# Three raw places instead of four for the chunks of W1, a ring of ten split operands, and warm-ups on half the zeros

## The diff under test

The raw places for W1 fall from 4 to 3, and the ring grows from 9 to 10 operands. The point at which finished banks are added to the output stays seven operands behind. With a ring of ten, chunk 3 begins with operand 9, inside the loop that fills the ring before VectorE turns to the last x1; its sums are now formed in that loop. The warm-up matmuls read one zeroed column group, not two, and the memset clears half as much.

```diff
-    RAW1, RING, RING_EARLY = 4, 9, 6
+    RAW1, RING, RING_EARLY = 3, 10, 6
...
-    ADD_AHEAD = RING - 2
+    ADD_AHEAD = RING - 3
...
     for n in range(SUMMED_EARLY, len(chunks)):
-        at = max(chunk_operands[n][0] - 2, RING)
+        first = chunk_operands[n][0]
+        at = max(first - 2, RING) if first >= RING else first
...
-            dve.memset(x_part(1, KT - 2, KT).bitcast(F32), 0.0).then_inc(zeros_ready, 1)
+            dve.memset(x_part(1, KT - 1).bitcast(F32), 0.0).then_inc(zeros_ready, 1)
...
             for i in range(RING_EARLY, RING):
+                for n in sums_before.get(i, []):
+                    sum_w1(n)
                 w1_lo(i)
             x1_lo(PAIRS - 1)
...
-                mm = pe.matmul(warm[:], x_part(1, KT - 2)[:, 0:P], x_part(1, KT - 1), start=(i == 0),
+                mm = pe.matmul(warm[:], x_part(1, KT - 1)[:, 0:P], x_part(1, KT - 1), start=(i == 0),
                                stop=(i == WARM + FILL - 1))
```

## The computation

```python
def reference(x, id0, id1, W0, W1, b, A, B):        # x: (8, 512, 2048)
    x = x + einsum('bsi,boi->bso', x, W0[id0])      # W0: (8, 2048, 2048)
    h = einsum('bti,bir->btr', x, A[id1])           # rank 16
    return x + einsum('bti,oi->bto', x, W1) + b + einsum('btr,bro->bto', h, B[id1]) * 2.0
```

## Baseline

| what | value |
|---|---|
| median of 3 runs (lowest to highest) | 354.66 us (354.4 to 354.99) |
| profiled execution, its own time | 354.0 us |
| its span, slowest core (all cores) | 352.2 us (349.8 to 352.2) |
| TensorE matmul busy | 345.8 us, 98% |
| TensorE's only listed wait | 2.0 us, for the zeros of the warm-ups |
| VectorE / ScalarE / GpSimd busy | 223.9 / 137.8 / 38.5 us |
| TensorE's share of the chain that ended last | 98% |
| granted clock, cores 0 to 3 / 4 to 7 | 0.998 to 1.000 / 1.000 |
| DMA | 47.66 MB, mean 135 GB/s |

### One profiled run, no edit

How to read it: one execution, slowest core, us unless ns; L and a number is a source line. 1 busy time by engine, 2 the same in 40 slices (tenths; PEclk the granted TensorE clock), 3 DMA queues, 4 the chain that set the end, 5 groups by cost and what they waited for, 6 DMA issues and landing times.

```text
span 352.2 us, 4001 instructions; the slowest of 8 cores (349.8 to 352.2 us)
## 1 busy us (share of the span) xinstructions
PE 345.8 (98%) x1520; PEld 286.2 (81%) x1520; DVE 223.9 (64%) x335; ACT 137.8 (39%) x194; POOL 38.5 (11%) x39
## 2 busy tenths in 40 slices
PE   7999999999999999999999999999999999999995
PEld 6888888888888888888888888888888888888884
DVE  2554242282357777541389999986689988777452
ACT  2533323172143343321252355844427334744420
POOL 3442221212211222111000000000000000000000
PEclk9999999999999999999999999999999999999999
DMA  4889683323221314313352773734332899971056
GB/s 146 214 254 248 221 195 119 95 86 119 67 112 63 119 60 121 118 60 87 123 179 91 156 231 97 174 123 148 132 136 89 177 214 185 234 149 29 2 128 111
DMA packets 13635, 47.66 MB, mean 135 GB/s; under 512 B 1680, under 2 KB 2064, under 8 KB 13488
## 3 DMA queue, kind: packets, MB, share of 16 engines
q1 hardware_dynamic: 8832, 29.71, 33.4%
q0 software_dynamic: 4784, 17.70, 16.4%
HBM read 43.21 MB, written 4.19 MB: 135 GB/s over the span
## 4 chain that ended last, share of the span: by engine, by line
PE 98%; DVE 0%; issue 0%
PE bank L754 49%; PE bank L869 14%; PE bank L870 14%; PE bank L874 14%; PE bank L803 2%; PE bank L767 2%; PE bank L776 1%; DVE x_lo L688 0%; PE bank L855 0%; PE bank L854 0%; PE bank L853 0%; DVE c L651 0%
## 5 line engine op out<-in xcount | busy, mean ns | idle before, releaser
L754 PE MATMUL bank<-x_hi,w_hi 128*128 128x512 f32 x256 | 98.6, 389 | 0.0
L754 PE MATMUL bank<-x_lo,w_hi 128*128 128x512 f32 x256 | 98.6, 389 | 0.0
L754 PE MATMUL bank<-x_hi,w_lo 128*128 128x512 f32 x256 | 98.6, 389 | 0.0
L874 PE MATMUL bank<-w_lo,x_hi 128*128 128x512 f32 x221 | 86.0, 389 | 0.0
L870 PE MATMUL bank<-w_hi,x_lo 128*128 128x512 f32 x221 | 86.0, 389 | 0.0
L869 PE MATMUL bank<-w_hi,x_hi 128*128 128x512 f32 x221 | 86.0, 389 | 0.0
L484 ACT ACTIVATE w_hi<-w_raw 128x512 fp32r<-128x512 f32 x96 | 56.8, 628 | 61.9 <-PE bank L874 30.5
L563 DVE TENSOR_TENSOR w_lo<-w_raw,w_hi 128x1024 fp32r<-128x1024 f32 x28 | 34.2, 1223 | 61.4 <-ACT w_hi L459 61.3
L629 DVE TENSOR_TENSOR w_lo<-w_raw,w_hi 128x512 fp32r<-128x512 f32 x96 | 62.5, 685 | 16.9 <-ACT w_hi L484 16.9
L459 ACT ACTIVATE w_hi<-w_raw 128x1024 fp32r<-128x1024 f32 x28 | 29.6, 1058 | 81.1 <-PE bank L754 80.8
L754 PEld LDWEIGHTS bank<-x_hi,w_hi 128*128 128x128 f32 x256 | 48.0, 188 | 10.1
(11 more groups left out here) (56 smaller groups left out, 190.1 us busy)
## 6 DMA issues: line engine op xcount, KB each, us to landing
w_raw<-w1T SPq DMA_DIRECT2D x16, 768.0 KB, 5.2
w_raw<-w1T SPq DMA_DIRECT2D x16, 512.0 KB, 5.3
y<-c SPq DMA_DIRECT2D x15, 256.0 KB, 9.4
x_raw<-xT SPq DMA_DIRECT2D x5, 512.0 KB, 5.9
x_raw<-xT SPq DMA_DIRECT2D x4, 256.0 KB, 4.5
x_last<-xT SPq DMA_DIRECT2D x1, 512.0 KB, 5.9
w_raw<-w0T,index POOLq DMA_INDIRECT x28, 4.4
b_raw<-bias SPq DMA_DIRECT2D x1, 256.0 KB, 6.6
```

Source lines behind the costliest of these rows:

```text
L754: mm = pe.matmul(bank[:], w0_split[g % SLOTS0][w_part][:, place], x_part(x_low, k), start=(k == 0 and not w_part and not x_low), stop=(k = ...
L874: mm = pe.matmul(bank[:], x_hi, w_lo[:], start=False, stop=ends, skip_group_check=goes_on)
```

## Forecast, written ahead of the run

The prediction took TensorE, busy 98% of the span, as the bound and summed 354.7 + 3.7 (seam) + 0.3 (later, VectorE) - 0.4 (start) = 358.3 us. It gave 358.2 us, with a range of 356.2 to 360.4.

## Timing with the edit

Run time went up by 2.8%.

| | kernel before | kernel after |
|---|---|---|
| time | 354.71 us (354.4 to 354.99) | 363.56 and 366.01 us |
| ratio, 95% interval | 1 | 1.0284 (1.0242 to 1.0326) |
| spans of the cores, profiled | 349.8 to 352.2 us | 353.4 to 361.1 us on the six cores at 0.985 of the clock or more |
| VectorE's waits for chunks of W1, 190 to 345 us | 1.5 to 4.4 us a core | 15.6 to 22.4 us on those six cores |

The change makes the kernel slower by 2.84%, about 10.1 us.

The account below looks back on a forecast made before the run.

Parts of the forecast that it names:

- The landing of chunk 3: At the seam between the layers: chunk 3's load leaves at 193.68 us and lands 5.2 us later, at about 198.9.
- The step at the seam: Between the layers, late chunk 3 is summed and split before the last pair of x1; TensorE stalls by about 3.7 us.
- adds its full length: Whole kernel: TensorE is busy 98% of the span, so anything that holds it up costs exactly the hold's length.
- VectorE resumes about as late as TensorE does, so little is added: After the seam: little further loss; chunk 6 may arrive a little late while VectorE is catching up, about 0.3 us.
- TensorE's only wait: In the profile before the change: TensorE's one listed wait is for the warm-up zeros, so a deeper ring removes none.
- The start: At the kernel's start: the memset falls from 0.91 us to about half, moving the rest up by about 0.4 us.

## Review

### Why the prediction was wrong

The prediction said 358.2 us, in a range up to 360.4; the kernel took 1.0284 times the time before, about 364.8 us. The direction and the place were right. The landing of chunk 3 was sized too small, the half clock behind the wait was missing, and what VectorE's lateness costs TensorE was put at almost nothing.

**The main cause.** With three raw places each load of a chunk of W1 leaves one chunk later (that of chunk 3 at 193.33 us on core 6 instead of 184.35), and VectorE, which forms sums and splits from it, hands TensorE its operands and free banks late. This alone costs 2.0%: with four places, a ring of nine and the old order, and only the loads held back as three places hold them, the kernel took 1.0199 times as long (1.0159 to 1.0240). The ring of ten adds the rest: it draws operand 9, and so the late chunk 3, ahead of the last pair of x1. With the ring of nine and three places the kernel took 1.0166 times as long (1.0145 to 1.0187), so the ring of ten and what follows from it cost some 4 us more. That this is the order and not the tenth operand rests on the trace: with ten operands and x1 put back ahead of operand 9 the wait at the low-rank product was gone on every core, but that kernel's time (1.0094 to 1.0262) is too wide to price it.

**The step at the seam: right in mechanism, too small.** Chunk 3 has to wait until VectorE has formed S2, a sum, from chunk 0; the sums and the split of operand 9 stand ahead of x_hi and x_lo of the last pair, and TensorE waits before the last low-rank product. The prediction said 3.7 us; the trace shows 2.9 to 6.0 us by core. The term that was mis-sized is the landing, the time from a load's issue to its data. The prediction took 5.2 us for it, the profile's median over the whole run, but on core 6 chunk 3 was used 7.3 us after its load had left, with VectorE waiting for it. The rest of that chain took 6.2 us to the end of the last x_lo, as forecast, and TensorE came to its wait 0.7 us sooner, by the earlier start. Three loads of 768 KB leave within a few microseconds there, and that they land late was to be read in the trace of the kernel before: for loads issued from 192 to 203 us on core 6 it says

```profile
w_raw<-w1T SPq DMA_DIRECT2D x3, 768.0 KB, 10.2
```

as the median of the three, on other cores 7.4 to 10.6 us. Chunk 3 leaves first of its three and lands sooner than their median (9.2 us on core 6 in the kernel after), so this row doesn't give its size; it shows that 5.2 us doesn't hold there. The metric is the slowest core, so the late one counts, not the median.

**The step that was missing: the clock.** The prediction said that what holds TensorE up "adds its full length", and charged no more. In the trace the granted clock falls to 0.50 in the wait (1.2 GHz instead of 2.4) and stays there for some microseconds of work: 0.93 + 1.63 = 2.6 us on core 6, all but some 0.2 of it half clock. Two runs show that idling does it. When the kernel before got nothing but a 4.9 us hold of TensorE at that place, it took 1.0243 times as long, 8.6 us more, with half clock behind the hold on all cores; when the idle time of the kernel after was filled with products of zeros, the clock stayed at 1.00 through the seam on all cores. The Trainium skill, "TensorE: Matmul & The Clock Gate", Part 1, has it that an idle array falls back to 1.2 GHz and that activity releases it. This trace agrees, with 0.50 behind the wait on core 6 and also on core 1, which waited 2.9 us; core 7, which waited 2.9 us as well, kept 1.00 from 200 to 220 us.

**The step that failed most: "VectorE resumes about as late as TensorE does, so little is added", at 0.3 us.** With x1 put back ahead of operand 9 the wait at the low-rank product was gone, and the kernel still took 1.0178 times as long (1.0094 to 1.0262). TensorE then waits for split operands, mostly at 204 to 217 us, and for bank adds near 313 us, together up to 6.1 us a core. The prediction followed TensorE's only wait and took VectorE's slack for granted: before the change VectorE waited 1.5 to 4.4 us a core for chunks from 190 to 345 us, after it 15.6 to 22.4 us on the six cores at 0.985 of the clock or more. Part of that is harmless: with three places and a ring of nine, core 6 had 17.0 us of it and ended at 351.8 us. By where TensorE's waits lie, it hurts where VectorE is behind already, at the seam on the core of each pair whose loads land last, and at the bank adds.

**The start: right in size, small in effect.** The memset fell from 0.91 to 0.48 us and the warm-ups began 0.53 us earlier on core 6. The first product of layer 0 began at 8.8 to 9.4 us, where it had been 9.0 to 10.2; the mean gain over the cores is 0.37 us, against 0.4 forecast. By core it runs from 0.1 us lost to 1.1 us won, so that the mean comes this close is partly luck; core 0, the slowest of the six, won nothing.

**What remains open.** The run filled with products of zeros was slower than the kernel after (1.0381), because TensorE waited up to 6.0 us for bank adds later; that a chunk landed late just before is shown on core 6, where VectorE waited 4.6 us for it, but why it did is not. How the 2.0% of the late loads divides between the seam and the later chunks was read from waits alone: with only chunk 3 late TensorE waited for split operands at the seam and for no bank add, with only the later loads late it was the other way round. No time on cores at full clock tells the two apart.

### What to carry to other kernels

A buffer taken from a load queue is paid for where loads bunch, so price the landing from the stretch in question and on the slowest core, not from the run's median. Give a late input its place in program order behind work that the bottleneck waits for sooner; a deeper ring can move it ahead unnoticed. And charge an idle spell of TensorE at its length plus the half clock behind it, which came to 2.6 us behind a spell of 6.0 us, and by core to 1.6 to 3.1 us behind a lone hold of 4.9 us (in that kernel's time 3.7 us).

### What the hardware showed unexpectedly

The cores come in pairs at the seam. Of the neighbours 0 and 1, 2 and 3, 4 and 5, 6 and 7, one had its three loads landed after a median of 6.8 to 7.9 us and the other after 9.2 to 9.8 us (three places, ring of nine). In the kernel before it was 8.0 and 10.6 for cores 1 and 0, and so on through the pairs, almost without harm, since the load of chunk 3 had left 9 us before the bunch. Which of the two is late changes: with three places and a ring of nine core 0 had 7.2 us and core 1 had 9.6. And once a pair did not split: with x1 put back cores 0 and 1 had 9.5 and 9.4 us. The Trainium skill, "HBM Reference", Specifications (TRN2), says that the two cores of a domain, a pair with one part of the memory, share its bandwidth. The trace agrees in so far as neighbours split into an early and a late one, but no run here took one core of a pair away. The length of a wait alone does not tell whether the clock falls. In the kernel after, a wait of 2.0 us on core 0 (for bank adds, at 313.5 us) was followed by half clock, and one of 2.9 us on core 1 at the seam too, while one of 2.9 us on core 7 was not; with products of zeros in the seam's idle time, waits for bank adds of 3.3 us on core 4 and 3.1 us on core 0 parted in the same way.
